# A decoder layer on one core: value products ahead of the small transposes, the qr copy behind the exponentials, and another order of SyncE's transfers

## What was changed

SyncE: in a stage the store of the values of item e = s-3 goes first, then vbd, then the read-back of the same item (vtm, one stage earlier than before), then the next Q and K. TensorE: valT's and x2's transposes and the wo product go behind the value products. ScalarE: from stage 4 on the qr copy stands behind the exponentials, x2 behind the evictions of the transposed weights, and the evictions of x2T and valT behind the qr copy. VectorE: the sums follow the values, then come the gates, and the y2 sum with its moments is last.

```diff
--- before.py
+++ after.py
@@ -406,12 +406,13 @@
                                      scr[:, :, u * SEQ:(u + 1) * SEQ]).then_inc(slot_sem("qk_in", par), 16)
 
             def phase_b(s, par):
-                b, e, d = s - 1, s - 3, s - 4
-                if live(d):
-
-                    need(sp, "valT_tr", d - 2)
-                    need(sp, "o_stored", d, 32, 32)
-                    sp.dma_start(vtm[:, par, :], o_scr[bass.ds(d * P * C, P * C)].rearrange("(t c) -> t c", c=C)).then_inc(slot_sem("vtm_in", par), 16)
+                b, e = s - 1, s - 3
+                if live(e):
+
+                    need(sp, "vn_done", e, 2, 2)
+                    for u in range(2):
+                        dst = o_scr[bass.ds((e * 2 + u) * SEQ * C, SEQ * C)].rearrange("(h r k d) -> (r k) h d", h=H, r=TOK, d=DK)
+                        sp.dma_start(dst, vn[u * SEQ:(u + 1) * SEQ, :, :].rearrange("p g (w d) -> p (g w) d", d=DK)).then_inc(sem("o_stored"), 16)
                 if live(b):
 
                     need(sp, "val_done", b - 2)
@@ -422,10 +423,9 @@
                         sp.dma_start(dst[:, w], src[w]).then_inc(slot_sem("vbd_in", 1 - par), 16)
                 if live(e):
 
-                    need(sp, "vn_done", e, 2, 2)
-                    for u in range(2):
-                        dst = o_scr[bass.ds((e * 2 + u) * SEQ * C, SEQ * C)].rearrange("(h r k d) -> (r k) h d", h=H, r=TOK, d=DK)
-                        sp.dma_start(dst, vn[u * SEQ:(u + 1) * SEQ, :, :].rearrange("p g (w d) -> p (g w) d", d=DK)).then_inc(sem("o_stored"), 16)
+                    need(sp, "valT_tr", e - 2)
+                    need(sp, "o_stored", e, 32, 32)
+                    sp.dma_start(vtm[:, 1 - par, :], o_scr[bass.ds(e * P * C, P * C)].rearrange("(t c) -> t c", c=C)).then_inc(slot_sem("vtm_in", 1 - par), 16)
 
 
             load_qk(0, 0)
@@ -446,7 +446,7 @@
             need(sp, "z_done", ITEMS - 1, 4, 4)
             sp.dma_start(land, xt[0:RUNS, 0:RUN, :].rearrange("p r c -> p (r c)")).then_inc(sem("land_in"), 16)
             phase_b(5, 1)
-            for s in range(6, ITEMS + 4):
+            for s in range(6, ITEMS + 3):
                 load_qk(s, s % 2)
                 phase_b(s, s % 2)
 
@@ -764,11 +764,6 @@
                     need(pe, "pos_done", q6 - 1)
                     counts(q6)
                     pe.matmul(ps[:, 7, P:P + E], tri[:, :], oh[:, q6, :], start=False, stop=True).then_inc(sem("rank_done"), 1)
-                if live(d):
-
-                    need_slot(pe, "vtm_in", d, par)
-                    need(pe, "y2_done", d - 1)
-                    pe.transpose(ps[:, 0, 0:P], vtm[:, par, :], ident[:, :]).then_inc(sem("valT_tr"), 1)
                 if live(c):
 
                     if c == 0:
@@ -784,15 +779,6 @@
                             mm.then_inc(sem("PTB_done"), 1)
                 if between:
                     between()
-                if live(r):
-
-                    need(pe, "x2_done", r)
-                    need(pe, "x2T_ev", r - 1)
-                    pe.transpose(ps[:, 1, 0:P], x2[:, r, 0:C], ident[:, :]).then_inc(sem("x2T_tr"), 1)
-                if live(d):
-
-                    need(pe, "valT_ev", d)
-                    pe.matmul(ps[:, 0, P:2 * P], valT[:, :], xwT[:, 3, :], start=True, stop=True).then_inc(sem("wo_done"), 1)
                 if live(c):
 
                     need_slot(pe, "vbd_in", c, par, 32)
@@ -806,12 +792,26 @@
                     mm.then_inc(sem("val_done"), 1)
                 if live(r):
 
+                    need(pe, "x2_done", r)
+                    need(pe, "x2T_ev", r - 1)
+                    pe.transpose(ps[:, 1, 0:P], x2[:, r, 0:C], ident[:, :]).then_inc(sem("x2T_tr"), 1)
+                if live(d):
+
+                    need_slot(pe, "vtm_in", d, par)
+                    need(pe, "y2_done", d - 1)
+                    pe.transpose(ps[:, 0, 0:P], vtm[:, par, :], ident[:, :]).then_inc(sem("valT_tr"), 1)
+                if live(r):
+
                     need(pe, "x2T_ev", r)
                     need(pe, "oh_done", r - 1)
                     need(pe, "pos_done", r - 1)
                     if r == 0:
                         pe.wait_ge(sem("wR_done"), 1)
                     pe.matmul(ps[:, 7, 0:E], x2T[:, :], wR[:, :], start=True, stop=True).then_inc(sem("logit_done"), 1)
+                if live(d):
+
+                    need(pe, "valT_ev", d)
+                    pe.matmul(ps[:, 0, P:2 * P], valT[:, :], xwT[:, 3, :], start=True, stop=True).then_inc(sem("wo_done"), 1)
 
             phase_a(ITEMS + 1, 1, between=lambda: phase_bc(1, 1))
             phase_bc(2, 0, between=lambda: phase_a(ITEMS + 2, 0))
@@ -992,19 +992,12 @@
             def phase_bc(s, par, between=None):
                 b, c, d = s - 1, s - 2, s - 4
                 r = s - 5
-                if live(s):
+                if s < 4:
 
                     need_slot(act, "qk_in", s, par, 32)
                     need(act, "SB_done", s - 2, 2, 2)
                     act.activation(qr[:, par, :, :].rearrange("k h (r c) -> k h r c", c=CH),
                                    qk[:, par, 1, :, :].rearrange("k c (h r) -> k h r c", r=TOK), ACT.Copy).then_inc(sem("qr_done"), 1)
-                if live(d):
-                    need(act, "valT_tr", d)
-                    act.activation(valT[:, :], ps[:, 0, 0:P], ACT.Copy).then_inc(sem("valT_ev"), 1)
-                if live(r):
-                    need(act, "y2c_done", r)
-                    need(act, "ln2_rstd", r)
-                    act.activation(x2[:, r, 0:C], y2c[:, :], ACT.Identity, scale=rs[:, 1:2]).then_inc(sem("x2_done"), 1)
                 if live(c):
                     need(act, "val_done", c - 1)
                     for n in range(2):
@@ -1013,9 +1006,9 @@
                 if between:
                     between()
                 if live(r):
-                    need(act, "x2T_tr", r)
-                    need(act, "logit_done", r - 1)
-                    act.activation(x2T[:, :], ps[:, 1, 0:P], ACT.Copy).then_inc(sem("x2T_ev"), 1)
+                    need(act, "y2c_done", r)
+                    need(act, "ln2_rstd", r)
+                    act.activation(x2[:, r, 0:C], y2c[:, :], ACT.Identity, scale=rs[:, 1:2]).then_inc(sem("x2_done"), 1)
                 if live(b):
                     need(act, "sumB_done", b - 1)
                     for n in range(2):
@@ -1023,6 +1016,19 @@
                         need(act, "pB_done", b, n + 1, 2)
                         need(act, "nB_done", b - 1, n + 1, 2)
                         act.activation(eB[:, heads, :], pB[:, heads, :], ACT.Exp).then_inc(sem("eB_done"), 1)
+                if s > 3 and live(s):
+
+                    need_slot(act, "qk_in", s, par, 32)
+                    need(act, "SB_done", s - 2, 2, 2)
+                    act.activation(qr[:, par, :, :].rearrange("k h (r c) -> k h r c", c=CH),
+                                   qk[:, par, 1, :, :].rearrange("k c (h r) -> k h r c", r=TOK), ACT.Copy).then_inc(sem("qr_done"), 1)
+                if live(r):
+                    need(act, "x2T_tr", r)
+                    need(act, "logit_done", r - 1)
+                    act.activation(x2T[:, :], ps[:, 1, 0:P], ACT.Copy).then_inc(sem("x2T_ev"), 1)
+                if live(d):
+                    need(act, "valT_tr", d)
+                    act.activation(valT[:, :], ps[:, 0, 0:P], ACT.Copy).then_inc(sem("valT_ev"), 1)
                 if live(r):
                     need(act, "gate", r, 2, 4)
                     need(act, "score_done", r - 1)
@@ -1319,14 +1325,10 @@
                     dve.tensor_reduce(out=posf[:, :], in_=orank[:, :], axis=AX.X, op=ALU.add).then_inc(sem("place"), 1)
                     need(dve, "place", q, 2, 2)
                     dve.tensor_copy(pos[:, q:q + 1], posf[:, :]).then_inc(sem("pos_done"), 1)
-                if live(d):
-                    need(dve, "x1o_done", d)
-                    need(dve, "y2c_done", d - 1)
-                    need(dve, "wo_done", d)
-                    dve.tensor_tensor(y2[:, :], ps[:, 0, P:2 * P], x1[:, at(d), :].rearrange("p o c -> p (o c)"), ALU.add).then_inc(sem("y2_done"), 1)
-                    moments(1, "ln2", d, y2[:, :])
                 if live(c):
                     values(c)
+                if live(b):
+                    sums(b)
                 if live(r):
 
                     need(dve, "logit_done", r)
@@ -1340,8 +1342,12 @@
                     dve.tensor_reduce(out=lpm[:, :], in_=lpri, axis=AX.X, op=ALU.max).then_inc(sem("gate"), 1)
                     need(dve, "gate", r, 4, 4)
                     dve.tensor_scalar(oh[:, r, :], lpri, lpm[:, 0:1], None, ALU.is_equal).then_inc(sem("oh_done"), 1)
-                if live(b):
-                    sums(b)
+                if live(d):
+                    need(dve, "x1o_done", d)
+                    need(dve, "y2c_done", d - 1)
+                    need(dve, "wo_done", d)
```

(2 more changed lines are left out.)

## What the kernel has to compute

```python
x = layernorm(x + self_attention(x))               # 16 heads, causal, ALiBi
Q = (x   @ wq.T + bq).reshape(b, H, 64, 8)         # H = 16; plain reshape, no transpose
K = (ctx @ wk.T + bk).reshape(b, H, 64, 8)
V = (ctx @ wv.T + bv).reshape(b, H, 64, 8)
attn = softmax(Q @ K.T * 8 ** -0.5 + mask) * mask
val  = (attn @ V).reshape(b, 64, 128)              # plain reshape again
x = layernorm(x + val @ wo.T + bo)
logits = (x @ w_red) @ normalized(wg).T            # 8 experts
expert, score = argmax(softmax(logits)), max(softmax(logits))
x = layernorm(x + score * ffn[expert](x))          # two layers, exact GELU
```

## Baseline

| what | value |
|---|---|
| median of 3 runs | 271.51 us |
| profiled execution, its own time | 265.62 us |
| its span | 263.4 us |
| PE busy | 223.5 us (85%) |
| DVE busy | 166.7 us (63%) |
| ACT busy | 113.4 us (43%) |
| POOL busy | 103.4 us (39%) |
| stretch 165 to 219 us: PE, DVE, POOL, ACT busy | 39.88, 37.59, 33.95, 24.62 of 54 us |
| granted TensorE clock, whole run; stretch 165 to 219 us | 0.871; 0.75 |

### One profiled run, no edit

How to read it: one execution, slowest core, us unless ns; L and a number is a source line. 1 busy time by engine, 2 the same in 40 slices (tenths; PEclk the granted TensorE clock), 3 DMA queues, 4 the chain that set the end, 5 groups by cost and what they waited for, 6 DMA issues and landing times.

```text
span 263.4 us, 4844 instructions
## 1 busy us (share of the span) xinstructions
PE 223.5 (85%) x1683; PEld 160.2 (61%) x1683; DVE 166.7 (63%) x455; ACT 113.4 (43%) x255; POOL 103.4 (39%) x110
## 2 busy tenths in 40 slices
PE   7869997999999998989896978988967447999940
PEld 3764665574839393746474967877856433586630
DVE  1645839384848587676649867879694544085660
ACT  2110332435363635434866547665443132265410
POOL 7001030303030303030336567568957233137775
PEclk9988999999999999999957795798696755599995
DMA  5863802311412332299095299888032110630000
GB/s 164 271 232 53 311 14 53 112 50 62 167 63 81 120 130 86 73 227 126 11 131 71 71 92 142 143 69 81 23 29 40 12 32 20 160 111 31 32 14 2
DMA packets 73913, 24.44 MB, mean 93 GB/s; under 512 B 61929, under 2 KB 70568, under 8 KB 73762
## 3 DMA queue, kind: packets, MB, share of 16 engines
q1 hardware_dynamic: 71554, 21.40, 40.1%
q0 software_dynamic: 864, 1.33, 1.6%
q10 hardware_dynamic: 1472, 1.41, 1.5%
HBM read 13.78 MB, written 10.53 MB: 92 GB/s over the span
## 4 chain that ended last, share of the span: by engine, by line
PE 49%; DVE 15%; issue 8%; DMA 8%; SPq 7%; POOL 7%; ACT 2%; POOLq 1%; DVEq 0%; ACTq 0%
PE ps L664 5%; PE ps L650 4%; PE ps L620 4%; PE ps L609 4%; PE ps L805 4%; PE ps L640 3%; DMA wo<-in_wo 3%; SPq L405 3%; SPq L422 2%; POOL nA L493 2%; PE ps L834 2%; DMA vtm<-o_scr 2%; DVE zs L1231 2%; PE ps L893 2%; POOL nB L521 2%
## 5 line engine op out<-in xcount | busy, mean ns | idle before, releaser
L493 POOL TENSOR_TENSOR nA<-eA,iA 128x1024 f32<-128x1024 f32 x8 | 15.5, 1934 | 83.2 <-DVE iA L1189 83.2
L620 PE MATMUL ps<-mT,xTa 128*64 128x512 f32 x128 | 29.2, 597 | 3.7 <-DVE zs L1231 3.7
L965 ACT ACTIVATE Zs<-ps 128x512 f32<-128x512 f32 x32 | 18.8, 597 | 28.3 <-PE ps L620 28.3
L609 PE MATMUL ps<-xTa,gT 128*128 128x128 f32 x224 | 26.4, 276 | 0.0
L609 PEld LDWEIGHTS ps<-xTa,gT 128*128 128x128 f32 x224 | 25.6, 192 | 1.0 <-issue 1.0
L511 POOL TENSOR_TENSOR pA<-sB,mB 128x512 f32<-128x512 f32 x16 | 16.8, 1050 | 16.6 <-DVE mB L1288 16.6
L805 PE MATMUL ps<-vbd,pT 128*128 128x128 f32 x128 | 22.1, 346 | 0.5 <-ACT pT L1012 0.4
L805 PEld LDWEIGHTS ps<-vbd,pT 128*128 128x128 f32 x128 | 21.4, 261 | 1.1 <-issue 1.0
L1247 DVE TENSOR_REDUCE mA<-ps 128x16 f32<-128x1024 f32 x8 | 9.8, 1224 | 17.1 <-PE ps L650 15.2
L521 POOL TENSOR_TENSOR nB<-eA,mk 128x512 f32<-128x512 f32 x16 | 20.4, 1295 | 0.1
L620 PEld LDWEIGHTS ps<-mT,xTa 128*64 128x64 f32 x128 | 9.3, 136 | 18.0 <-issue 13.5
(11 more groups left out here) (200 smaller groups left out, 453.9 us busy)
## 6 DMA issues: line engine op xcount, KB each, us to landing
bkt<-xt SPq DMA_DIRECT2D x8, 520.0 KB, 3.6
qk_scr<-qk SPq DMA_DIRECT2D x8, 384.0 KB, 2.5
qk<-qk_scr SPq DMA_DIRECT2D x16, 192.0 KB, 5.3
w<-in_w SPq DMA_DIRECT2D x1, 2048.0 KB
xt<-in_c_fill SPq DMA_DIRECT2D x1, 975.0 KB, 5.8
wq<-in_wq SPq DMA_DIRECT2D x2, 258.0 KB, 3.9
wk<-in_wk ACTq DMA_DIRECT2D x2, 256.0 KB, 3.7
xTa<-in_xT SPq DMA_DIRECT2D x2, 256.0 KB, 4.1
```

Source lines behind the costliest of these rows:

```text
L493: pool.tensor_tensor(nA[:, par, :].rearrange("p (h k) -> p h k", k=SEQ), eA[:, :, :], over(iA[:, :], SEQ), ALU.mult).then_inc(sem("nA_done ...
L609: mm = pe.matmul(ps[:, q, (h % 4) * P:(h % 4 + 1) * P], gT[:, h, :], xTa[:, i, :], start=True, stop=True)
L620: mm = pe.matmul(ps[w * SEQ:(w + 1) * SEQ, k, :], xTa[:, j, b * SEQ:(b + 1) * SEQ], mT[:, w, n * 4:(n + 1) * 4, :], start=True, stop=True)
L965: act.activation(Zs[:, b, g:g + 4, :].rearrange("p g e -> p (g e)"), bank((q + 2) % 4), ACT.Copy).then_inc(sem("Z_ev"), 1)
```

## Forecast, written ahead of the run

No engine is full in cross-attention, about 155 to 219 us; a ring of hand-overs sets each stage. Three longer stages +3.7, last stages +2.0, earlier store -0.7, about +5 us: 276.3 us, between 271.3 and 281.0.

## Timing with the edit

The edit cost 3.6% of the run time.

The changed kernel takes 274.8 us (median of 10 runs, 271.22 to 276.51); the kernel before, run beside it, 270.17 (263.79 to 271.89). The ratio is 1.0357, 95% interval 1.0266 to 1.0449: slower. Each ratio leaves out slow runs, here most of the ten of the kernel before, so it differs from that of the two medians. The profiled executions went from 265.62 to 273.37 us.

The account below looks back on a forecast made before the run.

Parts of the forecast that it names:

- the likeliest case: Whole kernel: slower by over 1%, chance 0.68; within 1% had 0.19, faster by over 1% 0.13.
- The rise: Whole kernel: three longer stages +3.7 us, last stages +2.0, earlier store -0.7, together about +5 us.
- the copy as what lengthens the stages: Stages of items 4 to 7: with the 2.0 us qr copy on the ring, three stages cost +3.7 us.
- one ring of 9.4 us: Cross-attention stages: scores to second exponential 4.5 us, copy 2.0, x2T and logits 0.7, gates 1.0, y2 1.0, hand-overs 0.2.
- the way to the other side: Cross-attention: copy hides in ScalarE's idle time, 8.0 us of waits go, about 265 us; faster by over 1% had 0.13.
- The last stages: Only the small chain is left; y2 waits for eviction, logits and gates, about +1.0 us in each of two stages, +2.0.
- the sum: Cross-attention stages: 3.7 + 2.0 - 0.7, about +5 us.
- The early store: Near 155 us: the values' store ahead of vbd frees VectorE's next values about 0.7 us earlier.

## Afterwards

### Why the prediction was right on the time, and wrong on what carries it

**The main cause.** The small work of a stage was moved behind the value products. It is the transposes of x2 and valT on TensorE, their evictions (ScalarE's copies out of the products' buffer), the output product wo, and VectorE's y2 sum with its moments. The logits stood behind the value products before too, but now wait for a transpose and an eviction first, and the gates now follow the sums. Before, the small work stood ahead of the value products, largely in time in which TensorE had to wait for the evictions of the transposed weights (pT) anyway: in the three stages these began at 168.64, 176.63 and 184.93, one takes 0.6 us, and the value products started at 169.83, 177.36 and 185.77, so the small work cost an estimated 0.6, 0.1 and 0.2 us there. Now it begins when the value products end, and the next stage's score products and score additions stand behind it on the same engines. With these orders put back, and the copy and SyncE's order left as changed, the kernel took 264.21 us against 265.77 for the kernel before (ratio 0.9967, interval 0.9922 to 1.0013), where the whole change has 1.0357. In the profiled executions, the three stages from the first score addition of item 4 to that of item 7 took 24.9 us with the orders put back, 24.55 before and 28.93 with the whole change.

**The forecast.** 276.3 us within 271.3 to 281.0 was forecast, from 271.5; 274.8 was measured, and slower was the likeliest case. The rise was forecast at about 5 us; the profiled executions differ by 7.7, and the ratio says 3.6%, an estimated 9.5 us of the 265.62 us of the kernel before's profiled execution. The starting value was high: beside the experiments the kernel before had medians of 265.8 to 267.1 us. A rise sized too small on a start that was too high came within 1.5 us of the measured time, and that part is luck.

**The step that failed: the copy as what lengthens the stages.** The prediction put the 2.0 us qr copy (ScalarE's copy of Q, which the next score products read), with the evictions behind it, on one ring of 9.4 us: scores, exponentials, copy, x2T's eviction, logits, gates, y2, next scores. It took the three stages' +3.7 us from it; without the copy that ring is 7.4 us, shorter than the 8.2 of a stage before. The stages grew by 4.4, but not by the copy alone. With the copy put back to the head of the stage they took 27.55 us against 24.55, 3.0 us of the 4.4, and the kernel was still 2.4% slower than before. With the copy alone moved, nothing was lost: ratio 0.9955.

What that ring left out is that on VectorE the values and sums, which wait for the value products, stand ahead of the gates. The changed kernel's trace has both cases (lmax is the first of the gates):

```profile
184.76 0.17 DVE L1336 TENSOR_REDUCE lmax<-ps 128x1 f32<-128x8 f32 x1 [1.06 <-PE ps L810]
...
186.64 0.69 DVE L1290 SCALAR_TENSOR_TENSOR sB<-ps,mk 128x512 f32<-128x512 f32 x1
...
191.91 0.61 DVE L1303 TENSOR_TENSOR vn<-ps,iB 64x128 f32<-64x128 f32 x2 [2.02 <-PE ps L791]
...
194.09 0.17 DVE L1336 TENSOR_REDUCE lmax<-ps 128x1 f32<-128x8 f32 x1
```

The three stages begin at 167.05, 177.53 and 186.64 and the last ends at 195.98. In the second the gates wait 1.06 us for the logits (L810): this is the predicted ring, 9.1 us against 9.4. In the first (10.5 us) and the third (9.3 us) VectorE waits for the value products instead, and the gates follow the sums without a wait.

What the runs showed in place of the one ring is several of nearly one length, made by the late small work. One leads through the copy and the evictions. One leads from the value products through values, sums, gates and lexp (ScalarE's exponential of the gates) to the copy and pT: 9.24 us with the copy at the head. A third leads through the gates to the rank products and the transposed weights: 10.0 us with y2 ahead of the gates. When one is opened, the next sets the stage, and so three ways of undoing a part (the copy at the head; the evictions ahead of the copy; wo and y2 ahead of logits and gates) gave 27.6, 31.0 and 30.5 us against 28.9. These lengths are of one execution each and are not the time: with the gates alone moved behind the sums the three stages took 27.93 us, but the kernel only 0.6% more.

**How the parts share the loss.** With copy and gates at their old places, and the transposes, evictions, wo and y2 still behind the value products, 2.1% stays (interval 0.75 to 3.5). The gates behind the sums alone cost 0.6% (0.06 to 1.1). The copy's new place, which cost nothing in the kernel before, may add to the loss where the small work is late: 2.4% without it and 3.6% with it, but the intervals overlap (1.4 to 3.3 and 2.7 to 4.5). The intervals are too wide to split the rest. TensorE's order and y2's place on VectorE were not told apart, as y2 needs wo; that stays open.

**The waits for the value products.** The prediction noted 8.0 us of VectorE's waits for them, and gave their removal as the way to the other side. They grew to 11.7 us (164 to 219 us before, 164 to 226 after). The copy no longer stands ahead of pT, but the score products start later, as they wait for copy, evictions and wo, and the value products with them.

**The last stages.** The prediction said that y2, behind eviction, logits and gates, costs 1.0 us in each of two stages. From the x2 of item 5 to that of item 7 the time rose from 7.75 to 9.82 us, +2.1: the size was right. Logits and gates are not the whole of it: with wo and y2 ahead of them the last stages still took 9.16 us, since valT's transpose and eviction wait behind x2's transpose. The 1.2 us between the score addition of item 7 and the x2 of item 5 and the 0.7 us behind the x2 of item 7 were missing from the sum.

**The early store.** The values' store ahead of vbd was to gain 0.7 us; the first score addition of item 4 came 0.64 us earlier. But with the copy alone moved and SyncE's order as before it came 0.62 us earlier too (167.07 against 167.69), so the gain is not shown to be the store's. SyncE's order, with the copy's, changed the time by less than 0.8% either way (ratio 0.9967, interval 0.9922 to 1.0013).

**TensorE's clock, left out of the sum.** Windows of the changed kernel (stretch, then busy us of PE, PEld, DVE, ACT, POOL, granted clock, DMA share, GB/s):

```profile
161.00:164.00 3.00, 0.37 (x4) 0.14 (x2) 1.67 (x4) 1.90 (x3) 3.00 (x4) 1.00 1.16 134
164.00:167.00 3.00, 1.56 (x24) 1.44 (x26) 1.73 (x7) 1.39 (x2) 1.20 (x1) 0.95 1.24 268
167.00:170.00 3.00, 3.00 (x25) 2.47 (x20) 2.70 (x6) 0.87 (x2) 2.11 (x4) 0.50 0.76 84
170.00:173.00 3.00, 3.00 (x15) 3.00 (x15) 0.00 (x0) 3.00 (x5) 2.62 (x3) 0.50 0.73 108
```

While TensorE waited for valT's eviction, which stands behind the exponentials and the copy, it was busy 0.37 of 3 us at full clock; then it took up the score products, and from 167 to 173 the granted clock was 0.50, the 1.2 GHz level: one set of value products took 3.76 us there, against 2.02 at full clock. The Trainium skill says that the default state is throttled and activity releases it ("TensorE: Matmul & The Clock Gate", What's actually happening); here the low level follows the idle stretch, so this stretch agrees. Not every fall in these traces has such a stretch ahead of it: in the kernel before the clock was 1.00 from 176 to 182 us, with TensorE busy 4.96 of the 6 us, and 0.50 from 182 to 188. From the score products of item 4 to those of item 7 the clock was 0.79 before and 0.70 after, and TensorE was busy 21.4 and 24.1 us with the same products. So up to 2.7 us of the 4.1 us between these two marks (28.06 against 23.92) is longer products. With the small work put back the clock was 0.86 and the busy time 19.4 us, so the lower level comes with the late small work; how the loss splits between waits and clock was not isolated.

### What to carry to other kernels

Small operations that a later stage needs belong where the engine would mostly wait anyway, ahead of the long operation, not behind it: here transposes, evictions and a 0.4 us product cost an estimated 0.1 to 0.6 us a stage ahead of the value products, and the five kernels that had them behind were 2.1 to 4.1% slower. When several engines are reordered at once, write down every ring that the new orders close, not the first one; rings of nearly equal length hide one another, and undoing a single part then shows little. The test that settles it is to leave one group of the moves in and put all others back.

### What was not expected of the hardware

The same sixteen value products took 2.02 us at full clock and up to 3.76 at half, within one kernel, and the granted clock in the three stages ranged from 0.64 (wo and y2 ahead of logits and gates) to 0.86 (copy and SyncE's order alone) with the same work. TensorE's idle time alone does not put them in order: between the score products of item 4 and those of item 7 it was idle 4.3 of 23.7 us at 0.86, and 3.3 of 28.5 us at 0.64. What sets the level there is open. ScalarE's order held to the letter: pT's evictions waited for a copy that waited for lexp, though the products that they evict were done. The Trainium skill calls that engine strictly first in, first out ("Perfetto Trace Analysis", Tensor Engine Instruction (MATMUL, LD_WEIGHTS)), and the chain with the copy at the head (185.06 lexp, 185.25 copy, 187.04 pT) agrees.
